# Token loads into the scan's ring memory behind the last sums, and scan steps between the stacks' loads and the first maxima

## The edit

The order of the body is changed in three places. Scan steps 38 to 42 of layer 0 stand in a block between the last step of `first` (which loads the temporal stacks) and the temporal maxima; before, 38 and 39 were woven into `first` and 40 to 42 into the exponentials that follow the maxima. Scan steps 44 to 47 of layer 1 stand in a block between `turn` (which loads the cross stacks) and the cross maxima; before, they were woven into `turn`. The head's load comes directly behind the last sums of layer 1, and its wait is now for those sums and no longer for the centring. The tokens, texts and position columns go to parts of `ring` that the scan has done with (`m_t1` and `bc_rest`), no longer to `xs`.

```diff
@@ beside
-    order = woven(first, rest[SPLIT:place("scan", 0, 40)]) + t_tops
-    order += woven(t_exps, rest[place("scan", 0, 40):place("sums", 0)])
+    order = woven(first, rest[SPLIT:place("scan", 0, 38)]) + rest[place("scan", 0, 38):place("scan", 0, 43)] + t_tops
+    order += woven(t_exps, rest[place("scan", 0, 43):place("sums", 0)])
     order += woven(s_tops, rest[place("sums", 0):second])
     order += woven(s_exps, rest[second:place("scan", 1, 27)])
-    order += woven(turn, rest[place("scan", 1, 27):place("sums", 1)])
-    order += woven(c_tops, rest[place("sums", 1):] + head[:ENTRY])
+    order += woven(turn, rest[place("scan", 1, 27):place("scan", 1, 44)]) + rest[place("scan", 1, 44):place("sums", 1)]
+    after = place("sums", 1) + 1
+    order += woven(c_tops, rest[after - 1:after] + head[:1] + rest[after:] + head[1:ENTRY])
@@ memory
-        tokens = xs[0:FEAT, 0, 0:IMG]
-        texts = xs[:, 0, IMG:T]
-        pe_cols = xs[:, 1, 0:IMG]
@@
+        tokens, texts, pe_cols = m_t1[0:FEAT, 0:IMG], m_t1[:, IMG:T], bc_rest[:, 0:IMG]
@@ sync engine, "load"
-                        sp.wait_ge(S["m_full"], at(em, "m_full", SLOT[("cen", L)] + 1 - PER["m_full"]))
+                        sp.wait_ge(S["y_sum"], at(em, "y_sum", 0))
```

## The program it belongs to

```python
h = x @ W_tok + pe                            # 1024 x 29 @ 29 x 128
h = concatenate([h, txt], axis=1)             # 1152 x 128
h = h + mamba(layernorm(h))                   # 2 layers
h = h + ffn(layernorm(h))

# a mamba layer (d_inner 256, state 16, conv 4)
xs = silu(conv(x @ Wi_x)); z = x @ Wi_z
dt, B, C = split(xs @ Wx); delta = softplus(dt @ Wdt + b)
hs[t] = exp(delta[t] * A) * hs[t-1] + delta[t] * xs[t] * B[t]
y[t] = sum_n(hs[t] * C[t]) + xs[t] * D
out = layernorm((y * silu(z)) @ Wo + x)

# ffn: the mean over tokens picks 1 of 4 experts of each kind
spatial = attention(xn, expert_s)             # 8 heads of 16, 1152 x 1152 scores
temporal = xt + causal_attention(xt, expert_t)
x = x + cross_attention(spatial, temporal)
x = x + mlp(ln(x))
```

## Where the time went without the edit

| what | value |
|---|---|
| median of 3 runs | 17041.14 us |
| the profiled execution's own time | 17053.0 us |
| its span | 17051.1 us |
| TensorE matmul busy | 13069.6 us (77%) |
| VectorE busy | 10741.9 us (63%) |
| ScalarE busy | 7113.1 us (42%) |
| GpSimd busy | 3094.8 us (18%) |
| granted TensorE clock, mean | 0.827 |

### Profiler output for the unedited kernel

The page is one execution under the profiler, slowest core; times in us unless marked ns, Lnnn a source line. Parts: engine busy times, 40 slices in busy tenths (PEclk is TensorE's granted clock), DMA queues, the critical chain, the costliest instruction groups (busy, mean ns, idle before and its releaser), DMA issues. The chain is left out here.

```text
span 17051.1 us, 198320 instructions
## 1 busy us (share of the span) xinstructions
PE 13069.6 (77%) x62344; PEld 5860.1 (34%) x62344; DVE 10741.9 (63%) x12274; ACT 7113.1 (42%) x10099; POOL 3094.8 (18%) x2596
## 2 busy tenths in 40 slices
PE   5577777877778777787777877777787777877878
PEld 2233333333333333333333333333333433333232
DVE  6766575665766667565665756657566576666743
ACT  2334444443444434444345443444444344443434
POOL 2312121111211112221122211212111121111200
PEclk8778888888888888888788887888888888887878
DMA  1111211112111121111112111121111211112110
GB/s 39 47 39 38 56 39 43 34 32 54 39 46 34 32 50 39 51 38 38 38 39 54 40 33 39 38 56 39 45 32 32 54 39 46 35 31 49 37 39 16
DMA packets 378568, 690.30 MB, mean 40 GB/s; under 512 B 51888, under 2 KB 250544, under 8 KB 373760
## 3 DMA queue, kind: packets, MB, share of 16 engines
q1 hardware_dynamic: 377440, 676.42, 16.7%
HBM read 567.09 MB, written 106.46 MB: 40 GB/s over the span
## 5 line engine op out<-in xcount | busy, mean ns | idle before, releaser
L1183 DVE TENSOR_REDUCE max<-PS 128x2 f32<-128x768 f32 (+2 forms) x4608 | 4021.9, 920 | 1991.9 <-PE PS L750 1637.3
L750 PE MATMUL PS<-k_stack,big 128*128 128x384 bf16 (+2 forms) x9216 | 2985.7, 425 | 1903.4 <-DVE max L1183 1529.0
L962 ACT ACTIVATE big<-PS 128x768 f32<-128x768 f32 (+2 forms) x4608 | 3397.7, 784 | 1564.6 <-PE PS L776 1194.9
L1251 POOL TENSOR_TENSOR ring<-ring 128x768 f32<-128x768 f32 x1536 | 2804.3, 1826 | 3308.0 <-DVE ring L1105 3140.2
L596 PE MATMUL PS<-ring,W 128*128 128x384 f32 x6144 | 2501.4, 530 | 87.9 <-POOL ring L1251 59.8
L1105 DVE TENSOR_TENSOR_SCAN ring<-ring,last 128x384 f32<-128x384 f32 x2048 | 2298.1, 1162 | 306.5 <-ACT ring L855 176.3
L776 PE MATMUL PS<-big,k_stack 128*128 128x384 bf16 (+2 forms) x9216 | 2162.8, 332 | 220.7 <-ACT big L962 107.9
L855 ACT ACTIVATE ring<-delta,a_neg 128x384 f32<-128x384 f32 x3072 | 1712.7, 608 | 1313.6 <-DVE ring L1105 1069.6
L1094 DVE TENSOR_TENSOR ring<-dx,PS 128x768 f32<-128x768 f32 x1536 | 1439.1, 937 | 1154.5 <-PE PS L672 1153.9
L750 PEld LDWEIGHTS PS<-k_stack,big 128*128 128x128 bf16 x9216 | 719.4, 109 | 4048.4 <-DVE max L1183 3369.5
L794 PE MATMUL PS<-big,v_aug 128*32 128x384 f32 (+2 forms) x18432 | 1948.1, 497 | 17.7 <-ACT big L962 17.7
(11 more groups left out here) (174 smaller groups left out, 10931.8 us busy)
## 6 DMA issues: line engine op xcount, KB each, us to landing
ring<-c_dram SPq DMA_DIRECT2D x1536, 192.0 KB, 3.0
parts_dram<-parts SPq DMA_DIRECT2D x288, 288.0 KB, 2.9
k_stack<-parts_dram SPq DMA_DIRECT2D x576, 144.0 KB, 5.1
big<-parts_dram SPq DMA_DIRECT2D x576, 144.0 KB
big<-params SPq DMA_DIRECT2D x16, 3084.0 KB, 10.8
h_dram<-ring SPq DMA_DIRECT2D x16, 576.0 KB, 2.8
hA<-h_dram SPq DMA_DIRECT2D x16, 576.0 KB, 3.8
big<-zero_dram SPq DMA_DIRECT2D x32, 288.0 KB
```

Source lines behind the costliest of these rows:

```text
L750: x = mm(dst, q_stack[:, r, 2 * p + j, qb * P:(qb + 1) * P], k_stack[:, r, 2 * p + j, c * C3:c * C3 + cols], start=True, stop=not diag)
L962: A(wts[:, n % 4, :, s:C3], PS[:, bank(step):bank(step) + 2, s:C3], ACT.Exp, scale=HD ** -0.5).then_inc(S[READ[step]], 1)
L1183: reduce(max3[:, qb, 2 * p:2 * p + 2, c], PS[:, b0:b0 + 2, 0:cols], AX.X, ALU.max).then_inc(S[READ[("max", q, i)]], 1)
L1251: add(state[:, r % RING, :, :], state[:, r % RING, :, :], c, ALU.mult).then_inc(S["out_ready"], 1)
```

## A guess before measuring

TensorE and VectorE take turns in the maxima, so waits for stacks (15.9 us) and tokens (8.5 us) lie on the path. 17041 - 119 - 83 = 16839 us; predicted 16840 us, 8 times in 10 between 16730 and 16970.

## Timing with the edit

The kernel now needs 0.8% less time.

| what | before | after |
|---|---|---|
| median of 3 runs | 17041.14 us | 16907.09 us (16879.54 to 16914.8) |
| profiled execution, span | 17051.1 us | 16877.7 us |
| TensorE matmul / VectorE busy | 13069.6 / 10741.9 us | 12993.9 / 10758.8 us |
| mean granted TensorE clock | 0.827 | 0.839 |

The ratio is 0.992 with a 95% interval of 0.9897 to 0.9942: 134 us faster by the medians (17041.14 - 16907.09). The profiled execution was the fastest of the three; the table's medians are the measure.

What follows compares the result with a forecast made beforehand.

Steps and rivals of the forecast that it cites:

- The tokens, 119 us forecast: Before the embedding matmuls: the earlier token load lands in time, so all 8.5 us of TensorE idle go in 14 turns, 119 us.
- The temporal block, 83 us forecast: Before the temporal maxima: two steps gained, 7 us, less 1 to 2 us of delay: 5.5 us in 15 turns, 83 us.
- Filling the wait, taken as the source of the gain: At the temporal stacks: two or three of five 3.6 us scan steps fill the 15.9 us of TensorE idle.
- The cross block, nothing forecast: At the cross stacks: more steps need C rows issued after the stacks, but the stacks start earlier; counted as nothing.
- The strongest way to slower: C rows behind the stacks take 10.6 us each time, delaying temporal and cross maxima: 13 us in 15 turns, 17117 us.

## Looking back

### Why the time fell in the range and one of the terms did not hold

The prediction was 16840 us, between 16730 and 16970, with a gain of 119 us from the tokens, 83 us from the temporal block and none from the cross block. The time was 16907.09 us, inside the range, with two thirds of the forecast gain (134 of 201 us). The main cause of the gain is the earlier load of the tokens: alone it took the kernel from 17044.2 to 16951.01 us, 93 us. That the time fell in the range is in part luck: the temporal block gave 5 of its 83 us, and the cross block gave 32 us for which the prediction had no reason.

- **The tokens, 119 us forecast.** Right in mechanism. TensorE's wait for them, 8.8 us in each of 14 turns, is gone entirely, and the two waits of the prologue stayed as said (30.8 us before, 30.7 after). The term that was off is the size: a wait removed was taken as time removed, but with the tokens alone the whole turn fell by 6.3 us, the cross maxima by 7.1 us. 93 us were measured; where the rest went is open.
- **The temporal block, 83 us forecast.** This step failed. The block puts five scan steps between the loads of the query stacks (the operands of the first maxima) and those maxima. The prediction said that two or three of the steps would fill the wait for the stack, and that the others would wait "for C rows that land about when the stacks do", at 1 to 2 us of delay to the maxima. The block alone gave 17039.17 us against 17044.2, ratio 0.9997 (0.9987 to 1.0007): nothing. A C row is the 192 KB that GpSimd needs in each scan step. Those of the last steps are issued behind both query stacks by the same queue, and landed behind both, while the maxima need only the first: in the turn read, the first query stack was complete at 8099.39, the second at 8106.20 and the C row at 8106.66. So the quoted words hold for the second stack and miss the first by 7.3 us, and GpSimd's and TensorE's work with the row comes on top. TensorE waited 10.5 us for GpSimd's product with that row, ahead of maxima that need nothing of it, because every engine follows one static order. From the last value step to the first maximum the time grew from 16.2 to 29.1 us. This ate the 8.6 us by which the stage ahead had become shorter and 4.3 of the 6.4 us by which the three stages behind had.
- **That the C rows are the cause** was shown by intervention. With the second query stack loaded behind the block, and all scan steps left in place, TensorE's wait fell to 5.7 us and the kernel took 16790.25 us, 117 us less than the changed one. With two steps in the block and not five it took 16808.6 us. So a block that did less work in the wait was faster by 98 us. In every one of 13 turns the first maximum came 0.9 us after the first query stack was complete in the kernel before and with two steps in the block, 12.0 to 13.8 us after it in the changed kernel, and 5.7 to 6.2 us after it with the second query stack behind the block.
- **Filling the wait, taken as the source of the gain.** It is the smaller part. With no block at all, the five steps given to the exponentials behind the maxima, the kernel took 16832.41 us, only 24 us more than with two steps in the wait, and the intervals of the two overlap. The larger part comes from taking two steps out of the stage that leads to the stacks' loads (85.8 to 76.9 us), so that the loads start earlier: some 87 us, an estimate from the kernel with no block (16832.41 us), the one with the tokens' load alone (16951.01 us) and the 32 us of the cross block. The prediction has no word on this effect at the temporal stacks.
- **The cross block, nothing forecast.** Alone it gave 32 us, 17011.98 us, ratio 0.9981 (0.9972 to 0.9991). The forecast that a wait for C rows would stay held (5.8 us of GpSimd against 5.0 before); what the 32 us come from is open.
- **The strongest way to slower** was the right mechanism at the right length: it said that C rows behind the stacks would take 10.6 us, and they took 10.2. It over-counted the loss, 13 us a turn at both stacks together. The temporal part came to +4.3 us at the first maximum (the longer gap less the shorter stage ahead). It was paid back behind: 3.1 us in the exponentials, which have three steps fewer, and 2.5 us in the spatial maxima, whose cause is open, as they were as short (174.5 us) with no block at all. The cross part lost nothing.

### What to carry to other kernels

Before work is moved into a wait for a transfer, ask what that work loads itself, and from which queue: if its own small loads are issued behind the large ones, it ends after them, and in a static order whatever stands behind it waits as well. In this kernel the steps that filled the wait were those whose operands were issued ahead of the large load, and it paid (117 us) to issue the part of the large load that is needed last behind the block. Look also at what delays the issue of the load, as here two steps taken out ahead of it were worth more (some 87 us, an estimate) than the same two steps put into the wait and not into a later stage (24 us).

### What the runs showed of the hardware

- A 192 KB C row landed in 3.0 us as a median of the whole run and in 10.1 us among the stacks' loads and the parts' stores, with the DMA engines busy for 94.6% of 30 us while 5.37 MB moved. Even a row issued ahead of the query stacks, but behind the key stacks, took some 10 us.
- In the stretches read, loads that the sync engine's queue issued one behind the other landed in that order: the first query stack at 8099.39, the second at 8106.20, the C row issued behind them at 8106.66.
- With one query stack fewer between (six loads of 144 KB and a fill of 288 KB), the time from the row's issue to its use fell from 10.2 to 6.8 us.
- A wait of TensorE of 8.8 us a turn, removed, shortened the turn by 6.3 us.
